# Two fused transformer layers on eight cores: the loop of layer 0 reordered by groups of heads, each engine in an order of its own

## The chip, the cores and the metric

The kernel runs on the eight cores of one Trainium2 chip. Every core runs the same program on its own half of one of the four sequences and there is no traffic between the cores. The time is microseconds on the device of the slowest core. Each core has five engines that run beside one another and meet only at semaphores: TensorE (PE in the rows, with its weight loads as PEld), VectorE (DVE), ScalarE (ACT), GpSimd (POOL) and SyncE (SP, which here issues the loads).

## The reference, cut to what matters

```python
x = L0_attn_x                                   # (4, 512, 128)
xn = layernorm(x)
s = attention0(xn)                              # 16 heads of 8, one global token ahead, block mask of 64
g = silu(moe0(xn))                              # 8 experts, top 2, inner width 256
x = x + s * g
xn = layernorm(x)
s = attention1(xn)                              # 16 heads of 64, relative bias
g = silu(moe1(xn))                              # 15 experts, top 3, and a shared one
return x + s * g

# moe0, for each expert e
gu = flat @ gate_up_proj[e] + gate_up_bias[e]
gate, up = minimum(gu[:, :I], 7), clip(gu[:, I:], -7, 7)
act = (up + 1) * gate * sigmoid(1.702 * gate)
down = act @ down_proj[e] + down_bias[e]        # weighted by the router and summed
```

## The kernel before

Everything is scheduled by hand: each engine has one program, and the order in which `layer0` and `layer1` call the small functions for an engine is the order in which that engine works. Only layer 0 is touched.

Layer 0 goes over 16 heads in 4 groups of 4 heads, and over 8 experts, each in two halves, which makes 16 units u. The first group's maxima are taken in an opening part. Then comes a loop of 24 steps, 6 for each group. In the steps of one group g these things are done, on several engines each:

- Maxima of the next group, six rounds: TensorE `tensor_maxima` forms scores in two banks `smax` (L450), VectorE `vector_maxima` reduces them (L475, and L471 for every third round). There is one such buffer, so a round's product waits for the reduction of the round before it (`max_taken`). After each third round `vector_lone` (L486) joins the result with one more maximum; its second call in a group releases `tensor_rows`, the "row product" (L495, L497), which opens the next group.
- Scores of this group, six pieces: `tensor_transposed` (L515), ScalarE `scalar_exp` (L528), then TensorE `tensor_weighted` three times (L544). ScalarE keeps the sum (`scalar_kept`, L554), TensorE turns it (`tensor_turned`, L559) and VectorE divides (`vector_normalise`, L565, L567).
- Four units of the experts: `tensor_part` twice a unit (L114, L115, L117), VectorE `vector_gate` (L636), ScalarE `scalar_up` and `scalar_tanh` (L645, L652), VectorE `vector_clamp` (L657, on `e_up`) and `vector_glu` (L662, `e_th` times `e_gate`), GpSimd `gpsimd_hidden` (L670). Two units make one expert's `tensor_down` (L697), which VectorE adds up (`vector_accumulate`, L711).
- Weights: ScalarE and GpSimd split two experts' weights a group (L606, L610) and four pieces of layer 1's (L1757, L1766, `late_h`, `late_l`).

The loop goes by steps: one step calls the entries of its own t on every engine, so that the engines' orders follow one pattern. Products of zeros (`keep_busy`, L124, on the tile `idle`) fill places where TensorE would have nothing to do; four stand ahead of the first row product.

Of the kernel before, what the change touches and what calls it, by code (L numbers as in the profile page):

```python
# [13 lines left out]
P = 128  # L14
# [5 lines left out]
AXX = mybir.AxisListType.X  # L20
# [5 lines left out]
NT = S // P  # L26
# [16 lines left out]
BUSY = (20, 4, 9, 13, 2)  # L43
RING = 3
LATE = 3 * P * (H // 2) // H
ALPHA, LIMIT, EPS = 1.702, 7.0, 1e-5
# [366 lines left out]
def attention0(nc, m, k, q4, k4, v0, z0, bank, proj, preset):  # L413
# [49 lines left out]
    def vector_maxima(dve, t):  # L463
        g, pair, rnd = t // ROUNDS, t % ROUNDS // 3, t % 3
        dve.wait_ge(s["smax_ready"], t + 1)
        if t == 0:
            dve.wait_ge(s["top_zero"], 1)
        if t % ROUNDS == 0 and g >= 2:
            dve.wait_ge(s["rows_made"], g - 1)
        if rnd == 2:  # L470
            nc.vector.reduce_max(tile3[:], smax[:], AXX).then_inc(s["max_taken"], 1)  # L471
            return
        at = 0
        for i in TILES[rnd]:
            ins = nc.vector.reduce_max(top[:, g % 2, i, 64 * pair:64 * pair + 64:32],  # L475
                                       smax[:, :, at:at + SEEN[i]], AXX)
            at += SEEN[i]
        if rnd == 1 and pair == 0:
            ins = nc.vector.tensor_copy(lone_max[:, g % 2, :], smax[:, 0, lone_at:S])
        ins.then_inc(s["max_taken"], 1)  # L480

    def vector_lone(dve, t):

        g, pair = t // ROUNDS, t % ROUNDS // 3
        dve.wait_ge(s["max_taken"], t + 1)
        nc.vector.tensor_tensor(top[:, g % 2, NT - 1, 64 * pair:64 * pair + 64:32], tile3[:],  # L486
                                lone_max[:, g % 2, 2 * pair:2 * pair + 2], ALU.max
                                ).then_inc(s["tops_ready"], 1)

# [260 lines left out]
def layer0(nc, m, k, x, w, loaded, later, const_parts):  # L750
# [3 lines left out]
    with ExitStack() as ctx:  # L754
# [43 lines left out]
                                       start=True, stop=True)  # L798
            ins.then_inc(g["out_ready"], 1)

        def place(t):

            return divmod(t - ROUNDS, ROUNDS)

        def unit_at(t):

            quad, i = place(t)
            return 4 * quad + (0, 1, None, 2, 3, None)[i] if i % 3 < 2 and quad >= 0 else None

        def glu_at(t):  # L810
            return unit_at(t - 1) if t > ROUNDS else None

        def down_at(t):

            quad, i = place(t)
            if i == 4 and quad >= 0:
                return 2 * quad
            return 2 * quad - 1 if i == 1 and quad >= 1 else None

        def late_at(t):  # L820

            return unit_at(t)

        def split_at(t):

            return (t - 2) // 3 if t % 3 == 2 and (t - 2) // 3 < E0 else None

        steps = range(ROUNDS, ROUNDS + STEPS)

        @block.tensor  # L830
        def _(pe):
            pe.wait_ge(g["idle_ready"], 1)
            keep_busy(nc, k["idle"], bank[:, 0, :], BUSY[0])
            loaded["const"](pe)
            pe.wait_ge(norm["var_ready"], 1)
            keep_busy(nc, k["idle"], bank[:, 0, :], 8)
            norm["tensor"](pe)
            keep_busy(nc, k["idle"], bank[:, 0, :], BUSY[1])
            loaded["masks"](pe)
            proj["tensor"](pe, 0, lambda: pe.wait_ge(norm["lo_ready"], 1))  # L840
# [18 lines left out]
            for t in steps:  # L859
                quad, i = place(t)  # L860
                if t < STEPS:
                    att["tensor_maxima"](pe, t)
                att["tensor_transposed"](pe, t - ROUNDS)
                if i == 0 and quad >= 1:
                    att["tensor_turned"](pe, quad - 1)
                if unit_at(t) is not None:
                    for part in range(2):
                        moe["tensor_part"](pe, unit_at(t), part,
                                           lambda e: e.wait_ge(proj["used"], 8))
                if t == ROUNDS + 1:  # L870
                    pe.wait_ge(proj["v_done"], 1)
                    route["tensor_turn"](pe)
                if t == ROUNDS + 2:
                    loaded["rows"](pe)
                    route["tensor_bias"](pe)
                if down_at(t) is not None:
                    moe["tensor_down"](pe, down_at(t), loaded["down"])
                if i == ROUNDS - 1 and quad + 1 < NG0:
                    att["tensor_rows"](pe, quad + 1)
                if i % 2 == 1:  # L880
                    att["tensor_weighted"](pe, 3 * quad + i // 2)
            att["tensor_turned"](pe, NG0 - 1)
            moe["tensor_down"](pe, E0 - 1, loaded["down"])
            tensor_turn(pe)
            tensor_out(pe)
            keep_busy(nc, k["idle"], bank[:, 6, :], BUSY[2])

        @block.vector
        def _(dve):
# [23 lines left out]
            for t in steps:  # L913
                quad, i = place(t)
                if t < STEPS:
                    att["vector_maxima"](dve, t)
                    if t % 3 == 2:
                        att["vector_lone"](dve, t)
                if unit_at(t) is not None:
                    moe["vector_gate"](dve, unit_at(t))  # L920
                if glu_at(t) is not None:
                    moe["vector_glu"](dve, glu_at(t))
                if unit_at(t) is not None:
                    moe["vector_clamp"](dve, unit_at(t))
                if i == 0 and quad >= 1:
                    att["vector_normalise"](dve, quad - 1)
                if t == ROUNDS + 2:
                    route["vector_acc"](dve)
                if down_at(t - 1) is not None:
                    moe["vector_accumulate"](dve, down_at(t - 1))  # L930
# [10 lines left out]
        def _(act):  # L941
# [20 lines left out]
            for t in steps:  # L962
                quad, i = place(t)
                att["scalar_exp"](act, t - ROUNDS)
                if unit_at(t) is not None:
                    moe["scalar_up"](act, unit_at(t))
                    moe["scalar_tanh"](act, unit_at(t))
                if t == ROUNDS + 2:
                    route["scalar_turn"](act)
                if split_at(t) is not None:  # L970
                    moe["scalar_split"](act, split_at(t), loaded["gu"])
                if late_at(t) is not None:
                    later["scalar"](act, late_at(t))
                if i == ROUNDS - 1:
                    if quad + 1 < NG0:
                        att["scalar_rows"](act, quad + 1)
                    att["scalar_kept"](act, quad)
# [5 lines left out]
        def _(pool):  # L983
# [24 lines left out]
            for t in steps:  # L1008
                if glu_at(t) is not None and glu_at(t) < UNITS0 - 1:
                    moe["gpsimd_hidden"](pool, glu_at(t))  # L1010
                if split_at(t) is not None:
                    moe["gpsimd_split"](pool, split_at(t))
                if late_at(t) is not None:
                    later["low"](pool, late_at(t))


def attention1(nc, m, k, xh, xl, w, han, z1, bank, v_done):
# [864 lines left out]
```

## Time and profile before

| | us |
|---|---|
| median of 3 runs | 215.89 (214.82 to 235.67) |
| profiled execution | 213.66 |
| its span on the slowest core (6) | 211.8 |
| spans of all cores | 208.6 to 211.8 |
| TensorE busy | 186.7 (88%) |
| VectorE busy | 143.8 (68%) |
| ScalarE busy | 120.4 (57%) |
| GpSimd busy | 91.0 (43%) |

A busy share is over the whole span. TensorE's includes the products of zeros, and its products are pipelined, so that a busy TensorE may still have room. The rows further down are of core 6 where they name no other.

### The profile page before, as it was taken

How to read it: one execution, taken by the hardware profiler on the slowest of the kernel's cores; microseconds unless marked ns; L12 is line 12 of the kernel's file. 1: busy time of each engine (PE TensorE's matmuls, PEld its weight loads, DVE VectorE, ACT ScalarE, POOL GpSimd, SP SyncE). 2: the span in 40 equal slices, each digit the busy share in tenths (PEclk: the TensorE clock that was granted, in tenths of full speed). 3: DMA queues.
4: the chain of work that ended last, by engine and by line, in shares of the span. 5: the costliest groups of instructions: out<-in, count | busy, mean ns of one | idle time of the engine just before them, and what ended most of it. 6: DMA issues, size and time to landing. Idle time of an engine off the chain costs nothing. (4 is left out here: it accounts for less than half of the span.)

```text
span 211.8 us, 4537 instructions; the slowest of 8 cores (208.6 to 211.8 us)
## 1 busy us (share of the span) xinstructions
PE 186.7 (88%) x1768; PEld 110.6 (52%) x1768; DVE 143.8 (68%) x315; ACT 120.4 (57%) x201; POOL 91.0 (43%) x107
## 2 busy tenths in 40 slices
PE   7999969888887797869868879899999999999992
PEld 2443322235443554445257353366677766778881
DVE  0748996767789878967694658878585676845333
ACT  3145236547666776667662024666759687695551
POOL 8490220444444543573550221335365463754740
PEclk9999996669999999999999999999999999999999
DMA  6962978111211101010000194000000000000000
GB/s 150 291 182 58 228 203 203 33 51 38 60 31 48 59 0 40 6 31 22 2 0 3 28 287 180 3 0 5 0 3 0 3 5 0 3 0 3 0 3 25
DMA packets 11732, 12.11 MB, mean 57 GB/s; under 512 B 632, under 2 KB 9640, under 8 KB 11584
## 3 DMA queue, kind: packets, MB, share of 16 engines
q1 hardware_dynamic: 11568, 11.55, 19.6%
q10 hardware_dynamic: 144, 0.28, 0.5%
q8 instruction: 14, 0.23, 0.5%
q14 instruction: 6, 0.05, 0.1%
HBM read 11.66 MB, written 0.17 MB: 56 GB/s over the span
## 5 line engine op out<-in xcount | busy, mean ns | idle before, releaser
L1176 POOL TENSOR_TENSOR a_pl<-a_p,a_ph 128x1024 f16<-128x1024 f32 (+1 forms) x16 | 33.6, 2099 | 34.5 <-ACT a_ph L1169 34.5
L670 POOL TENSOR_TENSOR e_hid<-e_th,e_up 128x512 f32<-128x512 f32 x15 | 19.7, 1316 | 21.4 <-issue 14.2
L528 ACT ACTIVATE a_pt<-bank 128x1024 f32<-128x1024 f32 (+2 forms) x24 | 21.1, 880 | 10.5 <-PE bank L515 10.5
L124 PE MATMUL bank<-idle 128*128 128x512 f16 x81 | 23.0, 415 | 2.2 <-POOL idle L984 1.3
L1163 ACT ACTIVATE a_p<-bank 128x1024 f32<-128x1024 f32 x16 | 16.4, 1023 | 14.6 <-PE bank L1154 11.0
L1111 DVE TENSOR_REDUCE a_mx<-bank 128x2 f16<-128x1024 f32 x16 | 19.6, 1226 | 1.0 <-PE bank L1100 0.3
L1766 POOL TENSOR_TENSOR late_l<-w_late,late_h 128x192 f16<-128x192 f32 x16 | 9.7, 608 | 23.4 <-ACT late_h L1757 23.3
L475 DVE TENSOR_REDUCE a_top<-bank 128x2 f16<-128x384 f32 (+2 forms) x24 | 19.0, 824 | 0.9 <-PE bank L450 0.9
L1169 ACT ACTIVATE a_ph<-a_p 128x1024 f16<-128x1024 f32 x16 | 16.9, 1056 | 0.3
L645 ACT ACTIVATE e_up<-bank,e_upb 128x512 f32<-128x512 f32 x16 | 11.0, 687 | 10.3 <-PE bank L117 10.2
L697 PEld LDWEIGHTS bank<-w_down,e_hid 128*128 128x128 f32 x128 | 15.5, 192 | 1.0
L697 PE MATMUL bank<-w_down,e_hid 128*128 128x128 f32 x128 | 15.6, 275 | 0.0
L1289 DVE SCALAR_TENSOR_TENSOR acc<-bank,cw,acc 128x128 f32<-128x128 f32 x32 | 9.8, 347 | 8.2 <-PE bank L1275 7.9
L636 DVE TENSOR_SCALAR e_gate<-bank,more 128x512 f32<-128x512 f32 x16 | 11.9, 746 | 4.9 <-PE bank L117 4.9
L124 PEld LDWEIGHTS bank<-idle 128*128 128x128 f16 x81 | 8.4, 106 | 12.9 <-issue 5.2
L114 PE MATMUL bank<-xh,w_guh 128*128 128x512 f16 x32 | 13.5, 421 | 0.8 <-DVE e_gate L636 0.8
L610 POOL TENSOR_TENSOR w_gul<-w_gu,w_guh 128x512 f16<-128x512 f32 x8 | 9.2, 1156 | 11.2 <-ACT w_guh L606 11.2
L117 PE MATMUL bank<-xl,w_guh 128*128 128x512 f16 x32 | 13.6, 425 | 0.0
L1200 PE MATMUL bank<-v_parts,a_pl 128*128 128x65 f16 x128 | 13.4, 193 | 0.0
L1202 PE MATMUL bank<-v_parts,a_ph 128*128 128x64 f16 x128 | 13.4, 195 | 0.0
L115 PE MATMUL bank<-xh,w_gul 128*128 128x512 f16 x32 | 13.4, 420 | 0.0
L1204 PE MATMUL bank<-v_parts,a_ph 128*128 128x65 f16 x128 | 13.4, 193 | 0.0
(204 smaller groups left out, 471.8 us busy)
## 6 DMA issues: line engine op xcount, KB each, us to landing
han<-rb_scratch SPq DMA_DIRECT2D x3, 1024.0 KB, 11.2
w_gu<-in_gu SPq DMA_DIRECT2D x8, 256.0 KB, 6.8
w_e<-in_e SPq DMA_DIRECT2D x4, 512.0 KB, 8.4
w_late<-in_late SPq DMA_DIRECT2D x16, 96.0 KB, 2.0
w_down<-in_down SPq DMA_DIRECT2D x1, 1024.0 KB, 10.3
more<-in_more SPq DMA_DIRECT2D x1, 553.0 KB, 7.1
w_proj<-in_proj SPq DMA_DIRECT2D x1, 512.0 KB, 10.0
first<-in_first ACTq DMA_DIRECT2D x1, 269.5 KB, 4.1
```

What stands on the lines that cost most here:

```text
L114: nc.tensor.matmul(out, wh, xh, start=not begun, stop=False)
L115: nc.tensor.matmul(out, wl, xh, start=False, stop=False)
L117: return nc.tensor.matmul(out, wh, xl, start=False, stop=True)
L124: nc.tensor.matmul(out, idle[:, 0:P], idle[:], start=True, stop=True)
L475: ins = nc.vector.reduce_max(top[:, g % 2, i, 64 * pair:64 * pair + 64:32], smax[:, :, at:at + SEEN[i]], AXX)
L528: nc.scalar.activation(pt[:, c % 3, 2 * pair:2 * pair + 2, 0:w], st[:, :, 0:w], ACT.Exp, scale=scale).then_inc(s["exp_done"], 1)
L670: nc.gpsimd.tensor_tensor(hid[:, u % 4, :], th[:, u % 3, :], up[:, u % 3, :], ALU.mult).then_inc(s["hid_done"], 1)
L697: ins = nc.tensor.matmul(out[:, i * C:(i + 1) * C], hid[:, (2 * e + half) % 4, i * P:(i + 1) * P], w["down"][:, e, half, :], start=half == ...
L1111: nc.vector.reduce_max(mx[:, p % 2, i, 0:P:D1], smax[:], AXX).then_inc(s["max_taken"], 1)
L1163: nc.scalar.activation(p32[:, t % 2], st[:], ACT.Exp).then_inc(s["exp_done"], 1)
L1169: nc.scalar.activation(ph[:, t % 2], p32[:, t % 2], ACT.Copy).then_inc(s["hi_ready"], 1)
L1176: nc.gpsimd.tensor_tensor(pl[:, t % 2, some], p32[:, t % 2, some], ph[:, t % 2, some], ALU.subtract).then_inc(s["lo_ready"], 1)
```

## The change

In layer 0 the loop by steps is replaced by a loop over groups (`quad`, from 0 to 4, the last being a rest), and in it every engine has its own list of entries. In the name `part(quad, 2, 1)` the second number counts the four units of a group, and the last one is the half (gate or up). Some entries are put off into the next group: the third weighted product, the last unit's `tanh`, `glu` and `clamp`, and the group's last `exp`. `tile3`, which holds the result of every third round, now has one copy for each pair of heads, with a wait that guards it. Eleven products of zeros instead of four stand ahead of the first row product. What is computed stays the same.

```diff
-BUSY = (20, 4, 9, 13, 2)
+BUSY = (20, 4, 9, 13, 2, 11)
-    tile3 = m.sb("a0_tile3", [P, 2])
+    tile3 = m.sb("a0_tile3", [P, 2, 2])
         if rnd == 2:
-            nc.vector.reduce_max(tile3[:], smax[:], AXX).then_inc(s["max_taken"], 1)
+            if t >= ROUNDS:
+                dve.wait_ge(s["tops_ready"], t // 3 - 1)
+            nc.vector.reduce_max(tile3[:, pair, :], smax[:], AXX).then_inc(s["max_taken"], 1)
             return
...
-            keep_busy(nc, k["idle"], bank[:, 2, :], 4)
+            keep_busy(nc, k["idle"], bank[:, 2, :], BUSY[5])
             pe.wait_ge(route["lg_taken"], 1)
             att["tensor_rows"](pe, 0)
...
+            for quad in range(0, NG0 + 1):
+                maxima(quad + 1, 0)
+                weighted(quad - 1, 2)
+                transposed(quad, 0)
+                part(quad, 0, 0)
+                part(quad, 0, 1)
+                turned(quad - 1)
+                transposed(quad, 1)
+                maxima(quad + 1, 1)
...
+                down(quad - 1, 1)
...
+                part(quad, 3, 1)
+                maxima(quad + 1, 5)
+                transposed(quad, 5)
+                down(quad, 0)
+                rows(quad + 1)
...
+            for quad in range(0, NG0 + 1):
+                glu(quad - 1, 3)
+                clamp(quad - 1, 3)
+                accumulate(quad - 1, 0)
+                maxima(quad + 1, 0)
+                gate(quad, 0)
+                normalise(quad - 1)
...
+                clamp(quad, 1)
+                glu(quad, 1)
+                maxima(quad + 1, 4)
+                gate(quad, 3)
+                glu(quad, 2)
+                maxima(quad + 1, 5)
+                lone(quad + 1, 5)
+                clamp(quad, 2)
...
+            for quad in range(-1, NG0):
+                hidden(quad, 1)
+                late(quad, 0)
+                late(quad, 1)
+                late(quad, 2)
+                split(quad, 0)
+                hidden(quad, 2)
+                late(quad, 3)
+                hidden(quad, 3)
+                split(quad, 1)
+                hidden(quad + 1, 0)
```

On GpSimd a stretch of the loop before alternates between the pieces for layer 1 (`late_l`), the hidden products (`e_hid`) and the split of an expert's weights (`w_gul`):

```order
L610 TENSOR_TENSOR w_gul<-w_gu,w_guh 128x512
L1766 TENSOR_TENSOR late_l<-w_late,late_h 128x192
L670 TENSOR_TENSOR e_hid<-e_th,e_up 128x512
L1766 TENSOR_TENSOR late_l<-w_late,late_h 128x192
L670 TENSOR_TENSOR e_hid<-e_th,e_up 128x512
```

In the changed kernel, on the same engine, one group reads so (the same three kinds at their new lines):

```order
L673 TENSOR_TENSOR e_hid<-e_th,e_up 128x512 x2
L1885 TENSOR_TENSOR late_l<-w_late,late_h 128x192 x3
L613 TENSOR_TENSOR w_gul<-w_gu,w_guh 128x512
L673 TENSOR_TENSOR e_hid<-e_th,e_up 128x512
L1885 TENSOR_TENSOR late_l<-w_late,late_h 128x192
L673 TENSOR_TENSOR e_hid<-e_th,e_up 128x512
L613 TENSOR_TENSOR w_gul<-w_gu,w_guh 128x512
```

Three late pieces and a split now stand in a row behind the second hidden product of a group, with nothing from VectorE to wait for between them.

On VectorE the end of a group before, from its last reduction but one to the adding up of an expert:

```order
L475 TENSOR_REDUCE a_top<-bank 128x2
L636 TENSOR_SCALAR e_gate<-bank,more 128x512
L662 SCALAR_TENSOR_TENSOR e_th<-e_th,e_gate 128x512
L657 TENSOR_SCALAR e_up<-e_up 128x512
L471 TENSOR_REDUCE a_tile<-bank 128x2
L486 TENSOR_TENSOR a_top<-a_tile,a_lone 128x2
L662 SCALAR_TENSOR_TENSOR e_th<-e_th,e_gate 128x512
L711 SCALAR_TENSOR_TENSOR acc<-bank,cw,acc 128x128 x4
```

The same place in the changed kernel:

```order
L477 TENSOR_REDUCE a_top<-bank 128x2
L639 TENSOR_SCALAR e_gate<-bank,more 128x512
L665 SCALAR_TENSOR_TENSOR e_th<-e_th,e_gate 128x512
L473 TENSOR_REDUCE a_tile<-bank 128x2
L488 TENSOR_TENSOR a_top<-a_tile,a_lone 128x2
L660 TENSOR_SCALAR e_up<-e_up 128x512
L665 SCALAR_TENSOR_TENSOR e_th<-e_th,e_gate 128x512
L660 TENSOR_SCALAR e_up<-e_up 128x512
L714 SCALAR_TENSOR_TENSOR acc<-bank,cw,acc 128x128 x4
```

The clamp moved from ahead of the last reduction to behind the join, and the last unit's glu and clamp now come after it too.

## Rows read from the trace of the kernel before

**Rows 1.** Stretches of core 6: the first, second and last group of the loop.

```profile
core 6: us, PE busy (x) PEld busy (x) DVE busy (x) ACT busy (x) POOL busy (x), PEclk, DMA share, GB/s
53.32:72.91 19.59, 16.20 (x144) 9.00 (x144) 16.42 (x34) 13.15 (x23) 9.55 (x10) 1.00 0.17 49
...
92.50:111.67 19.17, 16.16 (x153) 9.59 (x154) 13.69 (x28) 12.53 (x22) 9.57 (x9) 1.00 0.04 12
31.34:53.32 21.98, 18.80 (x112) 8.09 (x112) 15.48 (x25) 12.98 (x22) 7.21 (x8) 0.77 0.32 82
```

**Rows 2.** Spans and mean granted clock of two of the cores.

```profile
core 1: 208.8 us, clock 0.992
...
core 6: 211.8 us, clock 0.974
```

**Rows 3.** Timeline around the first row product: start, duration, engine, line, idle before.

```profile
28.66 1.03 PE L124 MATMUL bank<-idle 128*128 128x512 f16 x4
...
31.03 0.17 DVE L486 TENSOR_TENSOR a_top<-a_tile,a_lone 128x2 f16<-128x2 f32 x1
...
31.34 0.38 PE L495 MATMUL bank<-q,moved 128*128 128x512 f16 x1 [1.66 <-DVE a_top L486]
```

**Rows 4.** A stretch in the first group.

```profile
34.00:36.00 2.00, 2.00 (x9) 0.48 (x7) 0.75 (x1) 0.80 (x3) 0.00 (x0) 0.50 0.66 156
```

**Rows 5.** Waits in the second group: us in total, times, longest.

```profile
PE bank L495 <- DVE a_top L486: 2.7, 2, 1.4
```

**Rows 6.** Timeline of VectorE in the second group.

```profile
58.22 0.43 DVE L657 TENSOR_SCALAR e_up<-e_up 128x512 f32<-128x512 f32 x1 [0.62 <-ACT e_up L645]
58.56 0.25 DVE L565 RECIPROCAL a_r<-bank 128x16 f32<-128x16 f32 x1
...
59.05 1.09 DVE L475 TENSOR_REDUCE a_top<-bank 128x2 f16<-128x896 f32 x1
...
60.12 0.74 DVE L636 TENSOR_SCALAR e_gate<-bank,more 128x512 f32<-128x512 f32 x1
60.78 0.68 DVE L662 SCALAR_TENSOR_TENSOR e_th<-e_th,e_gate 128x512 f32<-128x512 f32 x1
61.38 0.42 DVE L657 TENSOR_SCALAR e_up<-e_up 128x512 f32<-128x512 f32 x1
...
62.76 1.22 DVE L471 TENSOR_REDUCE a_tile<-bank 128x2 f32<-128x1024 f32 x1 [0.96 <-PE bank L450]
...
64.02 0.17 DVE L486 TENSOR_TENSOR a_top<-a_tile,a_lone 128x2 f16<-128x2 f32 x1
64.10 0.68 DVE L662 SCALAR_TENSOR_TENSOR e_th<-e_th,e_gate 128x512 f32<-128x512 f32 x1
64.70 1.12 DVE L711 SCALAR_TENSOR_TENSOR acc<-bank,cw,acc 128x128 f32<-128x128 f32 x4
65.74 1.28 DVE L475 TENSOR_REDUCE a_top<-bank 128x2 f16<-128x384 f32 x2
...
66.93 0.74 DVE L636 TENSOR_SCALAR e_gate<-bank,more 128x512 f32<-128x512 f32 x1
```

**Rows 7.** GpSimd's groups of instructions in the second group: count, busy, mean ns.

```profile
L670 POOL TENSOR_TENSOR e_hid<-e_th,e_up 128x512 f32<-128x512 f32 x4 | 5.2, 1303 | 6.0 <-issue 4.7 <-DVE e_th L662 1.4
L610 POOL TENSOR_TENSOR w_gul<-w_gu,w_guh 128x512 f16<-128x512 f32 x2 | 2.3, 1158 | 0.0
```

**Rows 8.** Timelines where VectorE and GpSimd overlap; core 6, the last two core 1.

```profile
39.34 1.27 POOL L670 TENSOR_TENSOR e_hid<-e_th,e_up 128x512 f32<-128x512 f32 x1 [1.98 <-DVE e_th L662]
...
39.85 1.05 DVE L657 TENSOR_SCALAR e_up<-e_up 128x512 f32<-128x512 f32 x1 [0.65 <-ACT e_up L645]
...
99.72 1.51 POOL L670 TENSOR_TENSOR e_hid<-e_th,e_up 128x512 f32<-128x512 f32 x1 [0.95 <-issue]
100.19 1.59 DVE L662 SCALAR_TENSOR_TENSOR e_th<-e_th,e_gate 128x512 f32<-128x512 f32 x1
...
39.46 0.54 POOL L1766 TENSOR_TENSOR late_l<-w_late,late_h 128x192 f16<-128x192 f32 x1
...
39.74 0.29 DVE L486 TENSOR_TENSOR a_top<-a_tile,a_lone 128x2 f16<-128x2 f32 x1
```

More of the change, by code:

```diff
@@ L858, in _, with maxima @@
             pe.wait_ge(g["preset"], 4)
[L859 to L870, printed above, removed]
+            def maxima(q, i):
+                if 1 <= q < NG0:
+                    att["tensor_maxima"](pe, ROUNDS * q + i)
@@ new lines, in transposed, with turned, part, down @@
+            def transposed(q, i):
+                if 0 <= q < NG0:
+                    att["tensor_transposed"](pe, ROUNDS * q + i)
+            def turned(q):
+                if 0 <= q < NG0 - 1:
+                    att["tensor_turned"](pe, q)
+            def part(q, n, which):
+                if 0 <= q < NG0:
+                    moe["tensor_part"](pe, 4 * q + n, which, lambda e: e.wait_ge(proj["used"], 8))
+            def down(q, n):
+                if 0 <= q < NG0 and 2 * q + n < E0 - 1:
+                    moe["tensor_down"](pe, 2 * q + n, loaded["down"])
@@ L871, in _, with rows, weighted, route_turn @@
+            def rows(q):
+                if 1 <= q < NG0:
+                    att["tensor_rows"](pe, q)
+            def weighted(q, n):
+                if 0 <= q < NG0:
+                    att["tensor_weighted"](pe, 3 * q + n)
+            def route_turn(q):
+                if q == 0:
                     pe.wait_ge(proj["v_done"], 1)
                     route["tensor_turn"](pe)
-                if t == ROUNDS + 2:
+            def route_bias(q):
+                if q == 0:
                     loaded["rows"](pe)
@@ L875, in _ @@
                     route["tensor_bias"](pe)
[L876 to L881, printed above, removed]
+            for quad in range(0, NG0 + 1):
[7 more added lines that the diff above has]
+                maxima(quad + 1, 1)
+                route_turn(quad)
+                part(quad, 1, 0)
+                part(quad, 1, 1)
+                maxima(quad + 1, 2)
+                transposed(quad, 2)
+                down(quad - 1, 1)
+                part(quad, 2, 0)
+                maxima(quad + 1, 3)
+                route_bias(quad)
+                transposed(quad, 3)
+                weighted(quad, 0)
+                part(quad, 2, 1)
+                transposed(quad, 4)
+                maxima(quad + 1, 4)
+                weighted(quad, 1)
+                part(quad, 3, 0)
+                part(quad, 3, 1)
[3 more added lines that the diff above has]
+                rows(quad + 1)
@@ L912, in _, with maxima @@
             proj["vector"](dve, ROUNDS + 1)
[L913 to L927, printed above, removed]
-                    route["vector_acc"](dve)
-                if down_at(t - 1) is not None:
-                    moe["vector_accumulate"](dve, down_at(t - 1))
+            def maxima(q, i):
+                if 1 <= q < NG0:
+                    att["vector_maxima"](dve, ROUNDS * q + i)
@@ new lines, in lone, with gate, glu, clamp @@
+            def lone(q, i):
+                if 1 <= q < NG0:
+                    att["vector_lone"](dve, ROUNDS * q + i)
+            def gate(q, n):
+                if 0 <= q < NG0:
+                    moe["vector_gate"](dve, 4 * q + n)
+            def glu(q, n):
+                if 0 <= q < NG0:
+                    moe["vector_glu"](dve, 4 * q + n)
+            def clamp(q, n):
+                if 0 <= q < NG0:
+                    moe["vector_clamp"](dve, 4 * q + n)
+            def normalise(q):
+                if 0 <= q < NG0 - 1:
+                    att["vector_normalise"](dve, q)
@@ new lines, in route_acc, with accumulate @@
+            def route_acc(q):
+                if q == 0:
+                    route["vector_acc"](dve)
+            def accumulate(q, n):
+                if 0 <= q < NG0 and 2 * q + n < E0 - 1:
+                    moe["vector_accumulate"](dve, 2 * q + n)
+            for quad in range(0, NG0 + 1):
[5 more added lines that the diff above has]
+                normalise(quad - 1)
+                maxima(quad + 1, 1)
+                clamp(quad, 0)
+                gate(quad, 1)
+                maxima(quad + 1, 2)
+                glu(quad, 0)
+                lone(quad + 1, 2)
+                accumulate(quad - 1, 1)
+                maxima(quad + 1, 3)
+                gate(quad, 2)
+                route_acc(quad)
+                clamp(quad, 1)
+                glu(quad, 1)
+                maxima(quad + 1, 4)
+                gate(quad, 3)
[3 more added lines that the diff above has]
+                clamp(quad, 2)
@@ L961, in _, with exp @@
             att["scalar_rows"](act, 0)
[L962 to L968, printed above, removed]
-                    route["scalar_turn"](act)
[L970 to L977, printed above, removed]
+            def exp(q, i):
+                if 0 <= q < NG0:
+                    att["scalar_exp"](act, ROUNDS * q + i)
@@ new lines, in up, with tanh, route_turn, split @@
+            def up(q, n):
+                if 0 <= q < NG0:
+                    moe["scalar_up"](act, 4 * q + n)
+            def tanh(q, n):
+                if 0 <= q < NG0:
+                    moe["scalar_tanh"](act, 4 * q + n)
+            def route_turn(q):
+                if q == 0:
+                    route["scalar_turn"](act)
+            def split(q, n):
+                if 0 <= q and 2 * q + n + 2 < E0:
+                    moe["scalar_split"](act, 2 * q + n + 2, loaded["gu"])
+            def late(q, n):
+                if 0 <= q < NG0:
+                    later["scalar"](act, 4 * q + n)
@@ new lines, in rows, with kept @@
+            def rows(q):
+                if 1 <= q < NG0:
+                    att["scalar_rows"](act, q)
+            def kept(q):
+                if 0 <= q < NG0:
+                    att["scalar_kept"](act, q)
+            for quad in range(0, NG0 + 1):
+                tanh(quad - 1, 3)
+                exp(quad - 1, 5)
+                rows(quad)
+                kept(quad - 1)
+                late(quad - 1, 3)
+                exp(quad, 0)
+                up(quad, 0)
+                exp(quad, 1)
+                split(quad - 1, 1)
+                route_turn(quad)
+                late(quad, 0)
+                up(quad, 1)
+                tanh(quad, 0)
+                exp(quad, 2)
+                split(quad, 0)
+                late(quad, 1)
+                tanh(quad, 1)
+                exp(quad, 3)
+                tanh(quad, 2)
+                late(quad, 2)
+                up(quad, 2)
+                exp(quad, 4)
+                up(quad, 3)
@@ L1007, in _, with hidden, split, late @@
                     moe["gpsimd_split"](pool, split_at(t))
[L1008 to L1014, printed above, removed]
+            def hidden(q, n):
+                if 0 <= q < NG0 and 4 * q + n < UNITS0 - 1:
+                    moe["gpsimd_hidden"](pool, 4 * q + n)
+            def split(q, n):
+                if 0 <= q and 2 * q + n + 2 < E0:
+                    moe["gpsimd_split"](pool, 2 * q + n + 2)
+            def late(q, n):
+                if 0 <= q < NG0:
+                    later["low"](pool, 4 * q + n)
+            for quad in range(-1, NG0):
+                hidden(quad, 1)
+                late(quad, 0)
+                late(quad, 1)
+                late(quad, 2)
+                split(quad, 0)
+                hidden(quad, 2)
[3 more added lines that the diff above has]
+                hidden(quad + 1, 0)
 def attention1(nc, m, k, xh, xl, w, han, z1, bank, v_done):
```

18 lines of the change are left out of this document (2 added, 16 removed).

## The prediction

> **What bounds the kernel now.** I read the table of stretches first, cut at the row products that open the groups and, at the end, at the start of the last down product [rows 1]. The second group takes 19.59 us, the third, which is not shown, the same to the hundredth, the last 19.17 and the first 21.98. In the second group TensorE is busy for 16.20 us, VectorE for 16.42, ScalarE for 13.15 and GpSimd for 9.55. No engine fills the group; the two fullest each stand idle for some 3.2 us of it. The view of waits says why: two row products of that group's stretch wait 2.7 us for VectorE's join [rows 5], that is 1.35 each time, and in VectorE's timeline a reduction waits 0.96 for its product [rows 6]. So the loop is bound by the two engines waiting for each other in turn, not by either one's work.
>
> The first group has another reason. Its stretch has a granted clock of 0.77 [rows 1], and in it TensorE works at 0.50, its lower level of 1.2 GHz [rows 4]. Ahead of that stand four products of zeros from 28.66 and then 1.66 us without any work, until the join at 31.03 lets the row product go at 31.34 [rows 3]. The cores don't share this fate equally: core 1 has a mean clock of 0.992 and a span of 208.8, core 6, the slowest, 0.974 and 211.8 [rows 2]. About 3 us of the time is thus clock that core 6 lost and core 1 did not.
>
> **The eleven products of zeros.** Four of them take from 28.66 to about 29.7, at 0.22 us each once they follow one another (1.03 less one product's tail, over four, [rows 3]). Seven more take 1.5 us and end at 31.05 to 31.2, still ahead of 31.34. So on the path they cost nothing: the join of VectorE hides them. If VectorE came 0.3 earlier they would cost that 0.3. What they buy is the clock, if it fell because of the 1.66 us gap. Bounds: nothing, or all of what core 6 loses against the best core, 3.0. I take most of it, since the new order also leaves no place of over 0.6 us in the first group where TensorE has nothing ready.
>
> **The loop without any collision.** I add up VectorE's entries of a full group from start to next start [rows 6]. Reductions: first round 1.19 (65.74 to 66.93), second with its copy 1.07 (59.05 to 60.12), third with its join 1.34 (62.76 to 64.10), each twice: 7.20. Four gates at 0.66 (60.12 to 60.78): 2.64. Four glu at 0.60 (60.78 to 61.38): 2.40. Four clamps at 0.34 (58.22 to 58.56): 1.36. The division 0.49 (58.56 to 59.05). Two experts added at 1.04 (64.70 to 65.74): 2.08. Sum 16.17, and TensorE has 16.20 [rows 1]. Neither can go under 16.2. I walked through the new lists with these durations, letting each entry start when its engine is free and its semaphores are there. In the lists the entries that wait on another engine stand behind some other work: the row product stands behind a down product of 16 multiplications, the join no longer waits behind its own reduction for the first pair, and the group's third weighted product comes after the next maxima. Little waits; a full group comes to 16.2.
>
> The first group has no division, no adding up, and its last glu and clamp are put off: 16.2 - 0.5 - 2.1 - 0.9 = 12.7, and 0.6 for a copy of the router's part, about 1 until the first reduction starts, and about 1 of waits for first products: 15.3, at full clock. The last group has no maxima; there TensorE's own list and the end (last exp, last weighted product, turned sums) give 16.4. In all 15.3 + 2 x 16.2 + 16.4 = 64.1 against 21.98 + 2 x 19.59 + 19.17 = 80.3: 16.2 us less.
>
> **What the trace says against it.** VectorE and GpSimd stand in each other's way. A clamp that takes 0.42 takes 1.05 where a hidden product runs beside it, a glu that takes 0.68 takes 1.59, and the small join takes 0.29 in place of 0.17 beside a late piece [rows 8, 6]. In each case its excess ends about where the GpSimd instruction ends. In the loop before this happens hardly ever, because a hidden product starts when glu is done and VectorE then turns to reductions. The new lists lay them beside each other in three places of each full group:
> - The put-off clamp of the last unit. The third unit's hidden product waits for its own clamp, which now stands right before the last unit's glu and clamp. When that glu ends, GpSimd is next, and the last clamp waits for most of one hidden product (1.30, [rows 7]): 1.1. Bounds 0 and 1.3.
> - The third glu against a late piece: after the second glu GpSimd does a hidden product 1.30 and three late pieces of 0.54, while VectorE does a reduction, a gate and then this glu, about 2.2 later. It waits for the rest of a late piece: 0.2, bounds 0 and 0.5.
> - The join that releases the row product. GpSimd's split (1.16, [rows 7]) starts about 1.3 + 3 x 0.54 + 0.5 = 3.4 after the second glu, the 0.5 being its own wait for the third glu and the hop. VectorE reaches the join after 1.1 + 0.66 + 0.8 + 1.2 = 3.8. So the join meets a running split: 0.75, bounds 0 and 1.16. This is where the group's end is set, since the row product waits for it.
>
> That is 2.05 a full group, with VectorE the bound at 18.2. In the first group only the last two count (0.95); in the last I count 1.15, for the last units' glu and clamps against late and hidden pieces. Sum 0.95 + 2 x 2.05 + 1.15 = 6.2. The gain is 16.2 - 6.2 = 10.0 us; the span goes to 201.8 and the profiled time to 213.66 - 10.0 = 203.7. The median of the runs stands 2.2 above the profiled execution; I add half of it: 204.8.
>
> The Trainium skill (SBUF — State Buffer, section Who interferes with whom) states the rule behind this: a VectorE instruction with two SBUF inputs, or in a mode that uses two ports, and a GpSimd instruction take turns for a whole instruction, and whichever comes second is blocked. By that rule glu, clamp and join are caught, as the rows have it, and gates and reductions, which read PSUM, are not. Read without the rule and those rows the sum would stop at the gain of 16.2.
>
> ScalarE (13.15 of 16.2) and GpSimd (9.55) keep room. SP's loads move with the splits: each late piece is loaded when the third before it is split, and the bunched late pieces still leave over 1 us between load and use in my walk. A late load would cost ScalarE its following exp, some 2 us once a group; I count nothing and keep it in the range.
>
> **The rivals.**
> - *The collisions don't bite.* If the engines' real offsets are a few tenths different, join and clamp miss the GpSimd pieces: gain 14 to 16, time 198 to 200. For it: all three places hang on some tenths. Against it: the clamp's place follows from the lists alone.
> - *New waits take the place of the old ones.* Both engines have 16.2 of work, so each wait on one is lost on both; with 3.4 of it a group stays at 19.6. Then only the first group gains, about 6.2: 207.5, or 208.6 as median. For it: the single buffer of the maxima, which makes every round a trip between the two engines, is unchanged.
> - *The zeros don't hold the clock*, or some other core loses it later: 3.0 comes back on the slowest core, 207.8. For it: cores lose it at different times in the trace.
> - *Slower.* The lists make VectorE's ten catchable instructions of a group (four glu, four clamps, two joins) wait for GpSimd in earnest. The gain is 16.2 less four times the wait of a group: it is gone above 4.05 us a group, and the kernel is 2% slower above 5.1. A whole GpSimd instruction is 9.55 / 10 = 0.96 on average, so ten of them would cost 9.6; at 5.6 the time would be 221. Against it: GpSimd is idle for about 40% of a group.
>
> **How the numbers follow.** Forecast as counted 0.50 (200 to 209), collisions miss 0.14, old waits come back 0.20, clock lost 0.10, slower or eaten up by collisions 0.06. A measurement of this kernel tells about 2% from no change, which is 211.6. All of the first two cases lie under it, nine tenths of the clock's and three quarters of the returned waits': 0.88 faster, 0.08 within, 0.04 slower. The range 197 to 212 takes in both bounds of the three collisions and the returned waits, and leaves out the slower case.
>
> **What the profile after would show.** No idle time of over 0.5 us ahead of the first row product, and a granted clock near 1.0 in the first group; row products about 16 us, then twice about 18 us apart; VectorE nearly without idle time in the two full groups; joins of about 0.9 us, and one clamp of over 1 us a group; the last down product some 70 us after the first row product in place of 80. I am wrong if the joins are short (then faster than said), if TensorE shows waits for VectorE of 3 us a group that are not collisions, or if the clock is low in the first group again.

## The result and the profile after

The changed kernel takes 206.72 us (median) against 215.89, a ratio of 0.956 with a 95% interval of 0.948 to 0.963. The forecast was 204.8 with a range of 197 to 212. Ratios and intervals are of the fast runs alone, since in a slow one (223.22 here) half of the cores show a granted clock of 0.82 to 0.86. The changed kernel's profiled execution took 206.72 with a span of 204.9 on core 7, the slowest.

| core | first row product at | first group | second | third | last | all four |
|---|---|---|---|---|---|---|
| 6 before | 31.34 | 21.98 | 19.59 | 19.59 | 19.17 | 80.33 |
| 1 before | 31.44 | 18.84 | 19.59 | 19.60 | 19.17 | 77.20 |
| all eight after | 30.74 to 34.73 | 15.52 | 18.20 | 18.20 | 18.03 | 69.95 |

The lengths are steps from one row product to the next, the last one to the start of the last down product, as in [rows 1]. The last line holds for every core to within 0.02. The stretches of core 7 after, in the columns of [rows 1]:

```profile
34.73:50.24 15.51, 14.19 (x111) 6.81 (x111) 14.45 (x23) 11.82 (x20) 5.62 (x6) 1.00 0.26 77
50.24:68.44 18.20, 16.78 (x143) 8.70 (x143) 18.13 (x34) 12.83 (x22) 10.22 (x10) 1.00 0.18 52
68.44:86.64 18.20, 16.79 (x143) 8.70 (x143) 18.13 (x34) 12.84 (x22) 10.21 (x10) 1.00 0.14 38
86.64:104.67 18.03, 16.47 (x153) 9.33 (x154) 14.77 (x31) 13.14 (x23) 10.87 (x11) 1.00 0.06 16
```

Two things are to be seen. The clock is at 1.00 in all four, where core 6 before had 0.77 in the first. And VectorE is now the bound of the full groups: 18.13 of 18.20, where it had 16.42 of 19.59. It didn't get more work: it has the same 34 instructions.

The spans of the two cores that are needed below (core 6 is the one that [rows 1] show):

```profile
core 6: 201.7 us, clock 0.999
core 7: 204.9 us, clock 0.988
```

The timeline around the first row product of core 7 answers to [rows 3]:

```profile
32.06 2.54 PE L124 MATMUL bank<-idle 128*128 128x512 f16 x11
...
34.41 0.17 DVE L488 TENSOR_TENSOR a_top<-a_tile,a_lone 128x2 f16<-128x2 f32 x1
...
34.73 0.38 PE L498 MATMUL bank<-q,moved 128*128 128x512 f16 x1
```

The eleven zeros end at 34.60, and the row product follows at 34.73 instead of after 1.66 us without work. The timeline of the second group (row products, VectorE, GpSimd) answers to [rows 6] and [rows 8]:

```profile
49.01 1.15 POOL L613 TENSOR_TENSOR w_gul<-w_gu,w_guh 128x512 f16<-128x512 f32 x1
49.30 0.89 DVE L488 TENSOR_TENSOR a_top<-a_tile,a_lone 128x2 f16<-128x2 f32 x1
...
50.24 0.39 PE L498 MATMUL bank<-q,moved 128*128 128x512 f16 x1 [0.61 <-DVE a_top L488]
50.44 0.68 DVE L665 SCALAR_TENSOR_TENSOR e_th<-e_th,e_gate 128x512 f32<-128x512 f32 x1
50.60 1.66 POOL L673 TENSOR_TENSOR e_hid<-e_th,e_up 128x512 f32<-128x512 f32 x1 [0.44 <-DVE e_up L660]
51.04 1.50 DVE L660 TENSOR_SCALAR e_up<-e_up 128x512 f32<-128x512 f32 x1
52.46 1.11 DVE L714 SCALAR_TENSOR_TENSOR acc<-bank,cw,acc 128x128 f32<-128x128 f32 x4
...
56.16 1.15 POOL L613 TENSOR_TENSOR w_gul<-w_gu,w_guh 128x512 f16<-128x512 f32 x1 [1.34 <-ACT w_guh L609]
56.90 0.70 DVE L660 TENSOR_SCALAR e_up<-e_up 128x512 f32<-128x512 f32 x1
...
65.24 2.01 POOL L1885 TENSOR_TENSOR late_l<-w_late,late_h 128x192 f16<-128x192 f32 x3
65.46 0.87 DVE L665 SCALAR_TENSOR_TENSOR e_th<-e_th,e_gate 128x512 f32<-128x512 f32 x1
```

Four VectorE instructions are longer than their like elsewhere in the group (clamp 0.41, glu 0.68, join 0.15): the put-off clamp 1.50 behind a hidden product, the join 0.89 behind the split, the third glu 0.87 behind the late pieces, and, not foreseen, the first unit's clamp 0.70 behind the other split. The blocked instruction's own record is long; there is no idle time on VectorE in front of it. From start to next start the excesses are 1.08, 0.72, 0.19 and 0.28, in all 2.27. The other 30 slots, with these four at their undisturbed length, make 18.20 - 2.27 = 15.93. So VectorE's full group is 15.93 of work and 2.27 of standing behind GpSimd.

The 2.7 us of [rows 5] are the waits of the row products at both ends of the stretch, so a group has 1.35 of them. In the changed kernel it is 0.61 (0.65 ahead of the later row products), although the join itself is 0.7 longer: the down product that now lies ahead of the row product covers the rest. The view counts one row product here:

```profile
PE bank L498 <- DVE a_top L488: 0.6, 1, 0.6
```

### The profile page after: what moved, and what is told of

The parts are those of the page before. It is cut to its first block and busy times, and to the rows that moved or that the text cites. A ratio compares the mean times of both kernels' runs of the same rounds, so it can differ in the third digit from the quotient of the medians.

```text
span 204.9 us, 4557 instructions; the slowest of 8 cores (200.9 to 204.9 us)
## 1 busy us (share of the span) xinstructions
PE 186.9 (91%) x1775; PEld 109.3 (53%) x1775; DVE 147.1 (72%) x315; ACT 119.3 (58%) x201; POOL 92.1 (45%) x107
## 5 line engine op out<-in xcount | busy, mean ns | idle before, releaser
L673 POOL TENSOR_TENSOR e_hid<-e_th,e_up 128x512 f32<-128x512 f32 x15 | 20.6, 1373 | 27.6 <-DVE e_th L665 17.6
L124 PE MATMUL bank<-idle 128*128 128x512 f16 x88 | 24.9, 414 | 3.6 <-DVE n_var L149 1.4
L1230 DVE TENSOR_REDUCE a_mx<-bank 128x2 f16<-128x1024 f32 x16 | 19.6, 1226 | 1.0 <-PE bank L1219 0.3
L124 PEld LDWEIGHTS bank<-idle 128*128 128x128 f16 x88 | 9.0, 105 | 15.4 <-issue 7.1
L700 PE MATMUL bank<-w_down,e_hid 128*128 128x128 f32 x128 | 16.4, 281 | 0.8 <-issue 0.8
L700 PEld LDWEIGHTS bank<-w_down,e_hid 128*128 128x128 f32 x128 | 14.9, 191 | 2.2 <-issue 1.9
L114 PE MATMUL bank<-xh,w_guh 128*128 128x512 f16 x32 | 12.3, 385 | 0.9 <-DVE e_gate L639 0.5
L665 DVE SCALAR_TENSOR_TENSOR e_th<-e_th,e_gate 128x512 f32<-128x512 f32 x16 | 11.9, 742 | 1.4 <-ACT e_th L655 1.4
L1246 DVE CAST a_negs<-bank 128x256 f16<-128x256 f32 x8 | 3.4, 425 | 13.0 <-PE bank L1238 13.0
L117 PE MATMUL bank<-xl,w_guh 128*128 128x512 f16 x32 | 12.2, 380 | 0.0
```

The costliest lines, as they stand in the source:

```text
L673: nc.gpsimd.tensor_tensor(hid[:, u % 4, :], th[:, u % 3, :], up[:, u % 3, :], ALU.mult).then_inc(s["hid_done"], 1)
L700: ins = nc.tensor.matmul(out[:, i * C:(i + 1) * C], hid[:, (2 * e + half) % 4, i * P:(i + 1) * P], w["down"][:, e, half, :], start=half == ...
L1230: nc.vector.reduce_max(mx[:, p % 2, i, 0:P:D1], smax[:], AXX).then_inc(s["max_taken"], 1)
```

## The experiments

Seven kernels were run. Ratios are to the kernel before on the same chip.

**The zeros alone.** The kernel before with eleven products of zeros, its loop as it was:

```diff
-            keep_busy(nc, k["idle"], bank[:, 2, :], 4)
+            keep_busy(nc, k["idle"], bank[:, 2, :], 11)
```

> The kernel before, with eleven products of zeros ahead of the first row product in place of four, and nothing else. Theory A (the new order fills both engines and gives most; the zeros only keep the clock up in the first group): full groups stay at 19.6 us and the last at 19.2, the first group takes 18 to 19 us on every core with no granted clock under 1.0 before 38 us; ratio to the kernel before 0.985 to 0.995. Theory B (the clock of the first group is most of the gain): ratio 0.96 to 0.975, first group under 17 us.

Measured: 213.41, ratio 0.987 (0.982 to 0.992). The first group is 17.57 on six cores, 18.89 on core 7 and 20.41 on core 5. But the last group is 20.8 on four cores (0, 1, 6 and 7) and 19.17 on the others. So theory A holds for the ratio and for the full groups (19.6); the first group is shorter than its 18 to 19 on six cores, and the last misses its 19.2 on four. First the stretch of core 2, then three inside the first group of core 5, then a stretch over the last group of core 0:

```profile
31.64:49.20 17.56, 14.13 (x111) 7.04 (x111) 14.67 (x25) 13.05 (x22) 7.12 (x8) 1.00 0.40 113
```

```profile
35.00:39.00 4.00, 3.32 (x22) 1.05 (x22) 3.89 (x7) 3.71 (x7) 1.65 (x2) 1.00 0.37 110
39.00:43.00 4.00, 3.21 (x18) 2.08 (x19) 2.71 (x6) 1.98 (x4) 3.10 (x4) 0.64 0.11 29
43.00:47.00 4.00, 4.00 (x22) 0.99 (x21) 2.37 (x4) 2.18 (x4) 0.55 (x1) 0.51 0.25 66
```

```profile
89.00:112.00 23.00, 19.31 (x151) 12.13 (x150) 13.82 (x30) 12.94 (x22) 8.54 (x9) 0.93 0.02 6
```

At full clock the old order's first group is 17.57, so core 6 before lost 21.98 - 17.57 = 4.41 us to the clock, and core 1, which I had taken for undisturbed, still 1.27. The trace of before shows where; this is core 1:

```profile
37.00:41.00 4.00, 2.54 (x28) 1.23 (x26) 3.48 (x6) 3.16 (x6) 2.06 (x3) 1.00 0.17 50
41.00:45.00 4.00, 4.00 (x26) 1.05 (x22) 2.97 (x5) 2.28 (x4) 2.26 (x3) 0.59 0.27 76
```

TensorE works 2.54 of 4 us, and the clock is at 0.59 in the next stretch, near the lower level. Each of the eight cores has a stretch of 2 us at 0.50 there, between 42 and 46; five (0, 2, 5, 6 and 7) have an earlier fall too, soon after the row product. The gap of [rows 3] is thus only one of two places, and the zeros fill that one alone. With them only cores 5 and 7 lose the clock in the second place, core 5 after a stretch in which TensorE worked 3.32 of 4 us. So the zeros also go with fewer falls in the place that they don't fill: no core in 35 runs of the kernel before has a mean clock above 0.992, and 10 of the 32 in the four runs here have 0.996 or more. How they do that isn't shown. Why four cores lose it in the last group, where no wait differs in kind from before, wasn't tried and stays open.

**The order alone.** The changed kernel with four zeros:

```diff
-BUSY = (20, 4, 9, 13, 2, 11)
+BUSY = (20, 4, 9, 13, 2, 4)
```

> The changed kernel with four products of zeros again, so the new order alone. Theory A: full groups 18.2 us as in the changed kernel, since nothing in them hangs on the zeros; the first group 15.5 us on cores that keep the clock and up to 3 us more on those that lose it; ratio to the kernel before 0.955 to 0.97. Theory B: the first group goes back to 19 to 22 us on most cores, ratio 0.985 or more.

Measured: 206.93, ratio 0.957 (0.952 to 0.962), the same as the whole change. The gap ahead of the first row product is back, with the same 1.66 us on cores 1 and 2 (first and second row):

```profile
32.73 0.38 PE L498 MATMUL bank<-q,moved 128*128 128x512 f16 x1 [1.66 <-DVE a_top L488]
...
31.44 0.38 PE L498 MATMUL bank<-q,moved 128*128 128x512 f16 x1 [1.66 <-DVE a_top L488]
```

The stretches of the first group of the same two cores:

```profile
32.73:49.84 17.11, 15.78 (x112) 7.08 (x112) 14.47 (x23) 11.92 (x20) 5.62 (x6) 0.90 0.38 109
...
31.44:46.95 15.51, 14.19 (x111) 6.81 (x111) 14.46 (x23) 11.81 (x20) 5.62 (x6) 1.00 0.10 26
```

Core 1 pays 1.6 us behind the gap and core 2 nothing. Three of eight cores pay it (0, 1 and 5), and they lose no clock in the rest of the first group; the other groups are as in the changed kernel. In the new order the zeros are worth some 1.5 us on the cores that lose the clock without them, and in the time of the slowest core less than the interval can tell.

**The put-off clamp.** In VectorE's list of the changed kernel the adding up goes ahead of the clamp, so that the hidden product runs beside an instruction that reads PSUM:

```diff
                 glu(quad - 1, 3)
-                clamp(quad - 1, 3)
                 accumulate(quad - 1, 0)
+                clamp(quad - 1, 3)
```

> The changed kernel with the put-off clamp of a group's last unit behind the adding up of the expert, so that the hidden product of GpSimd has ended by then. Theory A (waits of VectorE for GpSimd are the bound of a full group): that clamp takes 0.4 to 0.6 us in place of 1.5, full groups 17.1 us in place of 18.2, last down product 67 to 68 us after the first row product in place of 69.9, ratio to the kernel before 0.94 to 0.945 where the changed kernel has 0.956. Theory C (TensorE is as full as VectorE and takes over at once): clamp as short, but groups of 17.9 us or more and a time within 0.7 us of the changed kernel's.

Measured: 203.56, ratio 0.945 (0.938 to 0.952); groups 15.52, 16.90, 16.90 and 17.30, all 66.61. The timeline of core 7 in its second group:

```profile
49.06 1.65 POOL L673 TENSOR_TENSOR e_hid<-e_th,e_up 128x512 f32<-128x512 f32 x1 [0.43 <-DVE e_up L660]
49.50 1.11 DVE L714 SCALAR_TENSOR_TENSOR acc<-bank,cw,acc 128x128 f32<-128x128 f32 x4
50.54 0.46 DVE L660 TENSOR_SCALAR e_up<-e_up 128x512 f32<-128x512 f32 x1
...
54.33 0.41 DVE L660 TENSOR_SCALAR e_up<-e_up 128x512 f32<-128x512 f32 x1
54.62 1.16 POOL L613 TENSOR_TENSOR w_gul<-w_gu,w_guh 128x512 f16<-128x512 f32 x1 [1.34 <-ACT w_guh L609]
```

The adding up takes its usual 1.11 beside the hidden product: VectorE isn't held up. The clamp behind it takes 0.46 in place of 1.50. The step of 1.30 is more than its 1.08, since VectorE now comes to the first unit's clamp before the split starts, and that one falls from 0.70 to 0.41. The full group is so 0.2 shorter than theory A's 17.1.

**The split and the join.** In GpSimd's list the split goes ahead of two of the late pieces:

```diff
                 late(quad, 0)
-                late(quad, 1)
-                late(quad, 2)
                 split(quad, 0)
                 hidden(quad, 2)
+                late(quad, 1)
+                late(quad, 2)
                 late(quad, 3)
```

> The changed kernel with GpSimd's split of the weights brought forward behind the first late piece, and the second and third late piece put behind the third hidden product, so that nothing of GpSimd runs when the join is due. Theory A: the join takes 0.17 us in place of 0.89, first group 14.8 us and full groups 17.5 in place of 15.5 and 18.2, ratio to the kernel before 0.943 to 0.95. Theory C: the join is short, the row product still comes 15.4 and 18 us after the one before it, because the down product or the last exp ahead of it ends then.

Measured: 204.33, ratio 0.946 (0.941 to 0.950); groups 14.80, 17.48, 17.48 and 18.12, all 67.88.

The timeline around the third row product of the slowest core:

```profile
63.68 1.62 POOL L613 TENSOR_TENSOR w_gul<-w_gu,w_guh 128x512 f16<-128x512 f32 x1
64.20 1.21 DVE L473 TENSOR_REDUCE a_tile<-bank 128x2 f32<-128x1024 f32 x1
65.44 0.17 DVE L488 TENSOR_TENSOR a_top<-a_tile,a_lone 128x2 f16<-128x2 f32 x1
65.67 0.39 PE L498 MATMUL bank<-q,moved 128*128 128x512 f16 x1
```

The split has ended at 65.30 (its 1.62 in place of 1.15 holds its own wait, for the third glu), the join takes 0.17, and each of the first three groups is 0.72 shorter, just the join's excess. The last group is longer by 0.1.

**Both.** The two edits together:

> Both moves at once: the put-off clamp behind the adding up, and GpSimd's split ahead of two of the late pieces. Theory A (VectorE's waits for GpSimd add up as separate terms): first group 14.8 us, full groups 16.90 less the 0.72 that the join loses, 16.2, which is the sum of VectorE's own entries; last down product 64.5 to 65.5 us after the first row product; ratio to the kernel before 0.932 to 0.938. Theory C (from some point TensorE is the bound): full groups stop at 16.6 us or more and VectorE shows waits for TensorE of over 0.4 us a group.

Measured: 202.04, ratio 0.938 (0.934 to 0.943); groups 14.80, 16.18, 16.18 and 18.12, all 65.28. The stretch of the second group of core 2:

```profile
49.74:65.92 16.18, 16.17 (x145) 8.59 (x144) 16.11 (x34) 12.72 (x22) 10.37 (x10) 1.00 0.21 59
```

In its timeline one clamp and one glu are still a little long, and the join is short:

```profile
51.57 0.47 DVE L660 TENSOR_SCALAR e_up<-e_up 128x512 f32<-128x512 f32 x1
...
63.65 0.88 DVE L665 SCALAR_TENSOR_TENSOR e_th<-e_th,e_gate 128x512 f32<-128x512 f32 x1
...
65.69 0.17 DVE L488 TENSOR_TENSOR a_top<-a_tile,a_lone 128x2 f16<-128x2 f32 x1
```

The two edits add up: 1.30 and 0.72 are 2.02, as 18.20 less 16.18 is. What is left in a full group is 15.93 of VectorE's work, 0.20 more for this glu and 0.05 for the clamp; TensorE with 16.17 is now as full as VectorE.

**The cover taken away.** In TensorE's list of the changed kernel the row product goes ahead of the down product that stands before it. This undoes one piece of the new order:

```diff
-                down(quad, 0)
                 rows(quad + 1)
+                down(quad, 0)
```

> The changed kernel with the row product ahead of the group's first down product, as in the order before, in place of behind it. Theory A (VectorE's join sets when the row product goes, and the down product hides TensorE's wait for it): the row product waits 2.4 to 2.7 us in place of 0.6, the down product's 1.9 us come after it, and the groups get longer by 0.5 to 1.5 us, ratio to the kernel before 0.963 to 0.975. Theory D (the place of the down product doesn't matter, since VectorE is the bound in any order): groups of 18.2 to 18.4 us and a ratio within 0.003 of the changed kernel's 0.956.

Measured: 213.24, ratio 0.990 (0.985 to 0.995): of the gain of 4.4% only 1.0% is left. The first group is 15.51, the full ones are 20.0 to 20.3 (18.64 in two places, where the clock held, and 21.46 on core 5, where the fall lasted longer), the last 21.5. The timeline of core 1 from the second row product:

```profile
48.77 0.61 PE L498 MATMUL bank<-q,moved 128*128 128x512 f16 x1 [2.59 <-DVE a_top L488]
49.60 3.00 PE L700 MATMUL bank<-w_down,e_hid 128*128 128x128 f32 x16
52.64 1.13 DVE L714 SCALAR_TENSOR_TENSOR acc<-bank,cw,acc 128x128 f32<-128x128 f32 x4 [1.59 <-PE bank L700]
...
58.14 2.05 PE L700 MATMUL bank<-w_down,e_hid 128*128 128x128 f32 x16
```

Its stretches around that place:

```profile
46.00:48.77 2.77, 0.19 (x8) 0.06 (x3) 2.73 (x4) 1.64 (x3) 2.69 (x4) 0.91 0.28 71
48.77:52.00 3.23, 3.23 (x18) 2.95 (x19) 2.28 (x3) 0.60 (x1) 1.65 (x1) 0.55 0.39 112
```

Without cover TensorE stands idle for 2.59 us ahead of the row product, and comes back with a granted clock of 0.55, near the lower level: the row product takes 0.61 in place of 0.39 and the down product 3.00 in place of 2.05. The wait itself costs 0.44 a group (18.64 against 18.20), since the down product only changes places with it. The clock costs another 1.4 to 1.6. In the last group, where TensorE on core 1 has no break from 93 to 105, the longer wait (2.63 in place of 0.65) is lost in full beside the clock: 21.5 for 18.03. Neither theory had counted that; the one of the cover was right about the place and wrong about the price.

**The last group.** The kernel of both edits, with GpSimd's list of the last group put back:

```diff
                 late(quad, 0)
+                if quad == NG0 - 1:
+                    late(quad, 1)
+                    late(quad, 2)
                 split(quad, 0)
                 hidden(quad, 2)
-                late(quad, 1)
-                late(quad, 2)
+                if quad < NG0 - 1:
+                    late(quad, 1)
+                    late(quad, 2)
                 late(quad, 3)
```

> e5 with GpSimd's list of the last group put back as in the changed kernel (the three late pieces in one block again), the other groups as in e5. Theory A (the last group's 0.8 us, 18.12 against 17.30 in e3, come from where the late pieces lie in it, since two of them now stand against the last glu and its followers): groups 14.8, 16.2, 16.2, 17.3, all 64.5, some 0.8 less than e5, ratio about 0.935. Theory D (the last group pays back what the others gain, because the layer 1 pieces have to be done by then and ScalarE and GpSimd have the same work left): the last group stays at 18.1 and all at 65.3.

Measured: 200.41, ratio 0.932 (0.927 to 0.938); groups 14.80, 16.17, 16.17 and 17.31, all 64.46 on all eight cores. With both edits alone (first fence, core 2) the last unit's glu stood behind a hidden product that started 0.12 ahead of it. Here (second fence, core 2) the third unit's glu meets the late pieces, and the last one is free:

```profile
96.09 1.70 DVE L665 SCALAR_TENSOR_TENSOR e_th<-e_th,e_gate 128x512 f32<-128x512 f32 x1 [0.20 <-ACT e_th L655]
```

```profile
90.73 1.04 DVE L665 SCALAR_TENSOR_TENSOR e_th<-e_th,e_gate 128x512 f32<-128x512 f32 x1
91.69 0.41 DVE L660 TENSOR_SCALAR e_up<-e_up 128x512 f32<-128x512 f32 x1
92.03 0.68 DVE L665 SCALAR_TENSOR_TENSOR e_th<-e_th,e_gate 128x512 f32<-128x512 f32 x1
```

So the last group paid nothing back: the 0.8 came from where its late pieces lay. This is the fastest version: its loop is shorter than that of the change by 69.95 - 64.46 = 5.49 us, and the ratio is 0.932 in place of 0.956.

## Why the prediction was right, and where it was not

**The bound.** Right in kind: two engines in turn waited for each other, and an order in which each has other work in the meantime takes most of the waits away. In the second group VectorE's idle time falls from 3.17 to 0.07 us and TensorE's from 3.39 to 1.42. But the wait on which the prediction rested this most, the row product's, comes once a group and is 1.35 of those 3.39. Another 1.16 is a wait for the reduction of the third round. Both lines are of the kernel before, core 6:

```profile
64.04 0.39 PE L450 MATMUL bank<-k,q 32*128 32x192 f16 x4 [1.16 <-DVE a_tile L471]
...
72.91 0.39 PE L495 MATMUL bank<-q,moved 128*128 128x512 f16 x1 [1.35 <-DVE a_top L486]
```

The cover taken away shows what the place of the row product is worth: 0.44 a full group, and 1.4 to 1.6 more where the clock falls. The order alone shows the gain of all the moves together; the others weren't tried one by one.

**The collisions.** Right in mechanism, and in place and size for the three that were counted: the put-off clamp 1.08 (forecast 1.1), the join 0.72 (0.75), the third glu 0.19 (0.2). Two experiments that change only what stands beside what took away the first two, and with them the first unit's clamp, and shortened the full group by 2.02. By the Trainium skill (SBUF — State Buffer, section Who interferes with whom) a VectorE instruction with two SBUF inputs (glu, join), or in a mode that uses two ports, can be blocked by GpSimd, and one with at most one SBUF input outside these modes is not. The trace agrees: the adding up, which has one input in PSUM and one in SBUF, keeps 1.11 beside a hidden product. A fourth collision, the first unit's clamp with 0.28, was not in the sum. The rival in which the collisions don't bite (198 to 200) fell with these rows; it is about the time that the last kernel reaches, in which most of them are moved out of the way.

**VectorE's own sum.** Mis-sized: 16.17 in the forecast, 15.93 by the slots after. The sum took the copy (0.07) and the join's wait for its own reduction (0.14) twice a group; each comes once. That took back the fourth collision, which is why the full group came out at 18.20 for a forecast of 18.2: two small errors that cancel by luck.

**The first and last group.** The forecast had 16.25 and 17.55; measured are 15.52 and 18.03. In the first group the join's 0.72 and the third glu's 0.22 (0.89 long) are what was counted, 0.95; without them it would be 14.58 and not 15.3, so its starts and waits were put 0.7 too high. For the last the forecast was 0.5 short: it counted 1.15 of collisions, where the trace has two put-off clamps of 1.49 and a glu of 1.04, and moving the clamps alone takes it from 18.03 to 17.31. In all 69.95 against 70.3, again by errors of both signs.

**The zeros and the clock.** This is the step that failed. "About 3 us of the time is thus clock that core 6 lost and core 1 did not" measured the loss against a core that had lost some itself, and it took the gap of 1.66 for the one place. By the runs the clock cost core 6 4.41 and core 1 1.27, and there are two places. In the old order the zeros take 1.3% off the time, and two of eight cores still fall in the second place. In the new order no core shows a fall in the second place, and the zeros are hardly needed: with four of them the time is the same. So what the prediction put down to the zeros the order does without them, and 3.0 was too small. The time didn't suffer from it, since the forecast added up the first group at full clock and had the 3.0 only in a rival. On core 6 the gain of 80.33 - 69.95 = 10.38 is made up of 4.41 of clock in the first group, 2.05 of order there, 1.39 twice and 1.14 in the last. The rival in which the clock isn't held (207.8) did not come about in the loop.

**The time around the loop.** The forecast span of 201.8 is what core 6 has: 201.7. But the slowest core is now core 7, and its first row product starts at 34.73 instead of 31.34. VectorE waited there for the input x for 7.5 us, against 5.6 on core 6 before, and the clock fell in the opening:

```profile
DVE n_stats L144 <- DMA x<-in_x: 7.5, 1, 7.5
```

```profile
16.00:20.00 4.00, 4.00 (x50) 2.50 (x48) 2.84 (x8) 1.74 (x6) 1.56 (x3) 0.87 0.13 37
20.00:24.00 4.00, 4.00 (x16) 1.01 (x14) 1.91 (x3) 1.38 (x3) 0.00 (x0) 0.71 0.15 36
```

Nothing in the change touches that load. With the loop equal on all cores, the slowest is the one whose opening is late, and the profiled execution loses 3.2 us by it (204.9 against 201.7). The forecast had no term for that, only the 1.1 us added for the median. Why the input lands later on one core than on another wasn't tried and stays open. Here the forecast and the measurement part, by 1.9 us.

**The other rivals.** Old waits coming back (208.6) did not happen: of TensorE's 1.42 us idle in a full group the longest wait is 0.61, and VectorE has none to speak of. The slower case needed 4.05 us of collisions a group; there were 2.27.

## What to carry to other kernels

Where VectorE and GpSimd stand in each other's way, an order by hand has to be made for both at once: put the instructions of GpSimd beside those of VectorE that they don't block (here the adding up, 1.11 us either way), and read the durations of VectorE's instructions for outliers, since such a wait shows as a long instruction and not as idle time. An order that keeps TensorE supplied can give more than its waits' worth: here a wait that cost 0.44 us a group itself cost another 1.4 to 1.6 by the clock behind it. So don't take the best core for an undisturbed one, but look at the granted clock of its stretches too. Once all cores take equally long for the loop, look at the opening.

## What the runs showed of the hardware that was not expected

The prediction had said that GpSimd comes next when the last unit's glu ends; how this looks in the records was new. A GpSimd instruction that waits for VectorE is let in between two VectorE instructions that follow each other: the hidden product starts at 50.60 behind the start of a glu at 50.44, and its record of 1.66 in place of 1.28 holds its own wait, while the next clamp's record of 1.50 holds the wait for it. Counted back from its end, the clamp's own 0.41 would start at 52.13, 0.13 ahead of the end of the hidden product's record at 52.26.

The clock fell after a gap of 1.66 us on some cores and not on others (five of eight before, three of eight with the order alone), and around a gap of 2.6 us in 22 of 24 places with the cover taken away. The full groups before, with a gap of 1.35 ahead of each row product, kept it at 1.00 [rows 1, 5].
